# Layer norm, attention and FFN on eight cores: x tiles of groups 8 to 15 turned by DMA, with other rule tables

### Which function is being tuned?

```python
xn = (x - mean(x)) / sqrt(var(x) + 1e-5)          # x is (2, 8192, 1024) fp32
latent = xn @ Wc_down                             # 1024 -> 512
q = (latent @ Wq_up)                              # 16 heads of 64
k, v = split(latent @ Wkv_up)                     # one head of k and v for all
att = softmax(where(causal, q @ k.T / 8, -inf))
s = (att @ v) @ Wc_proj
g = silu(silu(xn @ wg.T) * (xn @ wu.T) @ wd.T)    # int weights / 127, hidden 3072
out = x + s * g
```

### What does the change do?

For groups 8 to 15 the normalised tile is turned by a transposing DMA from `xn` to `xnT` on SyncE's queue, 32 transfers in all. The eight PE transposes of such a tile, the PSUM bank that they fill and the DVE copy out of it are gone. The DMA waits for the tile, for the V matmuls of the group before and for GpSimd's copy of that group's own rows. The plan counts it as a transfer of 512 KB with a weight of 2. The rule tables have other numbers in nearly every column, those of the early slots too.

```diff
--- before.py
+++ after.py
@@ -39,6 +39,7 @@
 NPASS = 4
 LB = NG - 4
 PRO = 4
+TURN = 8
 SCALE3 = 0.25 * SIG ** 3
 INF = 1e18
 PE_WORK = 1191e3
@@ -51,17 +52,17 @@
 SIDE = -1173.0
 AVB = 6
 RULE = {
-    "near": [4000.0, INF, INF, INF, INF, 5000.0, 5000.0, 5000.0, 5000.0, 4000.0, 2500.0, 3459.0, 3459.0, 3459.0, 3459.0, 2000.0],
-    "third": [285.0, 400.0, 400.0, 100.0, 100.0, 100.0, 285.0, 400.0, 400.0, 400.0, 600.0, 285.0, 285.0, 200.0, 200.0, 200.0],
-    "second": [285.0, 285.0, 285.0, 285.0, 285.0, 285.0, 350.0, 350.0, 350.0, 200.0, 200.0, 285.0, 285.0, 200.0, 200.0, 200.0],
-    "spare": [30000.0, 30000.0, -1318.0, -INF, 60000.0, 60000.0, 60000.0, 60000.0, -1318.0, -20000.0, -20000.0, -20000.0, -INF, -1318.0, -1318.0, -20000.0],
-    "av": [150.0, 0.0, 0.0, 0.0, 150.0, 70.0, 40.0, 40.0, 40.0, 40.0, 0.0, 70.0, 0.0, 0.0, 40.0, 150.0],
-    "keep": [7, 3, 4, 4, 4, 4, 4, 4, 7, 4, 4, 4, 4, 4, 6, 4],
-    "lazy": [150.0, 40.0, 80.0, -100.0, 40.0, 150.0, -200.0, 80.0, 0.0, 0.0, 0.0, 40.0, 0.0, -200.0, -200.0, 40.0],
-    "work": [-19.0, -19.0, -100.0, -19.0, -19.0, -19.0, -19.0, 40.0, 40.0, 40.0, 40.0, -100.0, 40.0, -100.0, -19.0, -19.0],
-    "m_x": [0.0, 500.0, 1000.0, 1000.0, 1000.0, 1000.0, 2000.0, 2000.0, 500.0, 500.0, 500.0, 500.0, 1000.0, 4500.0, 4500.0, 4500.0],
-    "m_w": [0.0, 0.0, 0.0, 2500.0, 0.0, 0.0, 0.0, 0.0, 700.0, 0.0, 0.0, 0.0, 0.0, 300.0, 300.0, 2500.0],
-    "m_e": [0.0, 0.0, 0.0, 0.0, 0.0, 500.0, 500.0, 500.0, 500.0, 500.0, 3000.0, 500.0, 500.0, 500.0, 1500.0, 1500.0],
+    "near": [INF, INF, INF, 6000.0, 500.0, 3000.0, 2000.0, 2000.0, 1000.0, 2000.0, 3459.0, 500.0, 2000.0, 4000.0, 500.0, 0.0],
+    "third": [800.0, 400.0, 400.0, 400.0, 400.0, 400.0, 400.0, 400.0, 400.0, 200.0, 200.0, 400.0, 600.0, 0.0, 800.0, 285.0],
+    "second": [350.0, 285.0, 285.0, 350.0, 285.0, 285.0, 285.0, 350.0, 285.0, 200.0, 200.0, 285.0, 285.0, 200.0, 350.0, 450.0],
+    "spare": [60000.0, 10000.0, 10000.0, -1318.0, -20000.0, -20000.0, -20000.0, -20000.0, -20000.0, -20000.0, -20000.0, -INF, -60000.0, -60000.0, -60000.0, -1318.0],
+    "av": [150.0, 70.0, 0.0, 40.0, 70.0, 70.0, 70.0, 40.0, 70.0, 70.0, 0.0, 0.0, 70.0, 70.0, 70.0, 70.0],
+    "keep": [2, 5, 7, 7, 5, 5, 5, 5, 5, 4, 4, 4, 4, 4, 5, 4],
+    "lazy": [-200.0, 0.0, -100.0, -100.0, 80.0, 80.0, 80.0, -200.0, 0.0, 40.0, 0.0, 40.0, -100.0, -100.0, -100.0, -100.0],
+    "work": [-200.0, -200.0, -200.0, -200.0, -19.0, -19.0, 100.0, -100.0, -19.0, 100.0, 40.0, -19.0, -19.0, -19.0, -19.0, 100.0],
+    "m_x": [2000.0, 500.0, 3000.0, 3000.0, 3000.0, 3000.0, 1000.0, 3000.0, 2000.0, 2000.0, 2000.0, 2000.0, 4500.0, 2000.0, 4500.0, 4500.0],
+    "m_w": [300.0, 300.0, 300.0, 1500.0, 2500.0, 2500.0, 700.0, 300.0, 0.0, 2500.0, 2500.0, 2500.0, 300.0, 2500.0, 2500.0, 2500.0],
+    "m_e": [1500.0, 3000.0, 3000.0, 500.0, 500.0, 500.0, 500.0, 500.0, 500.0, 3000.0, 500.0, 500.0, 500.0, 500.0, 500.0, 500.0],
 }
 
 
@@ -355,6 +356,13 @@
         evs = []
         for jj in range(4):
             j = 4 * g + jj
+            if g >= TURN:
+                yield lambda: ready(xn_tok.get(j), *[ev for ev in xnT_free[0] if ev is not None])
+                ev = p.load("sync", ("xT", j), 512, f"xd{jj}", [xn_tok[j]] + xnT_free[0], row=2)
+                p.at["xnT", j] = xn_free[j % 4] = ev
+                tp_done.add(j)
+                evs.append(ev)
+                continue
             yield lambda: max(ready(xn_tok.get(j), t_id), bank_t())
             b, fr = take(("xT", j))
             mm = pe(("xT", j), 56.0 * DK, [xn_tok[j], t_id] + fr, f"fill{b}")
@@ -1850,6 +1858,14 @@
                 q = step[1]
                 sp.wait_ge(*point(p.before["xo_last", q]))
                 s_eng.dma_start(xo_last[:, q, :], xo_d[(LB + q) * 128:(LB + q + 1) * 128, :]).then_inc(S[f"x{q}"], 16)
+            elif kind == "xT":
+                j = step[1]
+                g = j // 4
+                sp.wait_ge(*at("xn", j))
+                sp.wait_ge(*at("V", g - 1))
+                sp.wait_ge(*at("own", g - 1))
+                s_eng.dma_start(xnT[:, :, j % 4 * 128:(j % 4 + 1) * 128], xn[:, j % 4, :],
+                                transpose=True).then_inc(S[f"xd{j % 4}"], 16)
             elif kind == "hold":
                 sp.wait_ge(*at(*step[1]))
             elif kind == "ident":
```

### What does the profiler show before the change?

One profiled execution on the slowest core, in us unless ns is written; L12 is line 12 of the kernel. 1 busy time (PEld: TensorE's weight loads), 2 busy tenths in 40 slices (PEclk: granted clock), 3 DMA queues, 4 the chain that ended last, 5 costly groups with the idle time before them and its releaser, 6 DMA issues.

```text
span 1385.7 us, 46280 instructions; the slowest of 8 cores (1374.1 to 1385.7 us)
## 1 busy us (share of the span) xinstructions
PE 1331.7 (96%) x18080; PEld 795.7 (57%) x18080; DVE 644.7 (47%) x1140; ACT 1173.0 (85%) x1239; POOL 336.6 (24%) x429
## 2 busy tenths in 40 slices
PE   3879999999899999999999999999999999999998
PEld 3546566566565655655656556555655555555554
DVE  5868887685554552633523343333413333333124
ACT  3346677778989799898999899899899999999996
POOL 3425354333342421211213231100103210000020
PEclk9999999999999999999999999999999999999999
DMA  9887666778656373321333242122134312221111
GB/s 208 183 149 179 174 178 154 172 217 220 155 141 206 132 199 109 108 77 59 113 130 117 73 142 70 55 78 77 48 116 140 129 63 68 74 76 48 48 70 61
DMA packets 64499, 166.83 MB, mean 120 GB/s; under 512 B 7520, under 2 KB 13920, under 8 KB 64288
## 3 DMA queue, kind: packets, MB, share of 16 engines
q1 hardware_dynamic: 51552, 128.88, 28.2%
q0 software_dynamic: 12736, 35.00, 13.9%
HBM read 157.70 MB, written 33.55 MB: 138 GB/s over the span
## 4 chain that ended last, share of the span: by engine, by line
PE 86%; DMA 6%; DVE 4%; issue 3%; POOL 1%; ACT 1%; SPq 0%; DVEq 0%; POOLq 0%; ACTq 0%
PE ps L1207 22%; PE ps L1193 20%; PE ps L1178 19%; PE ps L1221 12%; PE ps L1340 4%; DMA xt<-xb 3%; DMA wq_sb<-wq 2%; PE ps L1263 2%; PE ps L1288 2%; PE ps L1252 2%; PE ps L1302 2%; PE ps L1270 1%; DMA h_sb<-xb 1%; DMA wdr<-wd 1%; PE ps L1329 1%
## 5 line engine op out<-in xcount | busy, mean ns | idle before, releaser
L1410 ACT ACTIVATE p_sb<-ps,nbias 128x1024 bf16<-128x1024 f32 (+1 forms) x1024 | 1058.4, 1135 | 112.3 <-PE ps L1178 103.1
L1207 PE MATMUL ps<-own_f,wgu_sb 128*128 128x512 bf16 x1536 | 390.2, 380 | 7.1 <-DVE h_sb L1676 3.1
L1193 PEld LDWEIGHTS ps<-vaug,p_sb 128*128 128x128 bf16 x8192 | 304.1, 97 | 124.4 <-issue 65.6
L1193 PE MATMUL ps<-vaug,p_sb 128*128 128x65 bf16 x8192 | 352.5, 193 | 2.4 <-DVE p_sb L1598 1.4
L1178 PE MATMUL ps<-qT,kT 64*128 64x256 bf16 (+2 forms) x4352 | 326.5, 268 | 3.4 <-issue 1.1
L1178 PEld LDWEIGHTS ps<-qT,kT 64*128 64x128 bf16 x4352 | 164.0, 94 | 177.1 <-issue 150.8
L1793 POOL TENSOR_TENSOR p_sb<-p_sb,mask_sb 128x512 bf16<-128x512 bf16 x60 | 70.1, 1169 | 596.6 <-ACT p_sb L1410 596.5
L1221 PE MATMUL ps<-wdr,h_sb 128*128 128x512 bf16 x768 | 203.0, 380 | 3.3 <-DMA wdr<-wd 2.3
L1207 PEld LDWEIGHTS ps<-own_f,wgu_sb 128*128 128x128 bf16 x1536 | 126.6, 97 | 134.0 <-issue 33.4
L1655 DVE COPY g_sb<-ps 128x512 f32<-128x512 f32 x96 | 66.2, 689 | 186.8 <-PE ps L1207 186.6
L1417 ACT ACTIVATE t_sb<-g_sb 128x512 f32<-128x512 f32 x96 | 61.6, 642 | 52.6 <-DVE g_sb L1655 52.2
(11 more groups left out here) (112 smaller groups left out, 976.2 us busy)
## 6 DMA issues: line engine op xcount, KB each, us to landing
wgu_sb<-wgub SPq DMA_DIRECT2D x64, 512.0 KB, 3.2
xt<-xb SPq DMA_DIRECT2D x57, 512.0 KB, 7.3
wdr<-wdb SPq DMA_DIRECT2D x72, 256.0 KB, 4.2
wgu_sb<-wgu POOLq DMA_DIRECT2D x32, 512.0 KB, 7.7
wgub<-wgu_sb SPq DMA_DIRECT2D x24, 512.0 KB, 7.3
out<-acc_sb POOLq DMA_DIRECT2D x28, 256.0 KB, 3.1
wdr<-wd POOLq DMA_DIRECT2D x24, 256.0 KB, 8.3
wdb<-wdr SPq DMA_DIRECT2D x24, 256.0 KB, 7.3
```

Source lines behind the costliest of these rows:

```text
L1193: mm = eng.matmul(ps[:, c:c + 65], pv[:, blk * 128:(blk + 1) * 128], vaug[:, t + tt, 0:65], start=first and i == 0, stop=last and tt == 1, ...
L1207: mm = eng.matmul(bank(b), wgu[:, s, a, k, :], own_f[:, :, k, :], start=k == 0, stop=k == DK - 1)
L1410: act_eng.activation(dst, src, AF.Exp, bias=nbias[:, e % 2, hg // 2:hg // 2 + 1], scale=0.125).then_inc(S["exp"])
```

### What were the times without the change?

| | before |
| --- | --- |
| median of 3 runs | 1388.12 us |
| the profiled execution: its own time, span of its slowest core (core 7) | 1387.3 us, 1385.7 us |
| spans of the 8 cores | 1374.1 to 1385.7 us |
| PE busy | 1331.7 us (96%) |
| ACT busy | 1173.0 us (85%) |
| DVE busy | 644.7 us (47%) |
| POOL busy | 336.6 us (24%) |
| SyncE's queue | 128.88 MB, 28.2% of 16 DMA engines' span |
| chain that ended last | PE 86%, DMA 6%, DVE 4%, issue 3% |
| granted TensorE clock, mean of core 7 | 0.998 |
| turning an x tile on PE (L1252) | 544 matmuls of 128x128, 41.9 us busy |
| copy of a turned tile (L1498) | 58 on DVE, median 0.681 us; 6 on ACT (L1444), 1.024 us |

### What did the forecast say?

It took TensorE as the bound where the change acts, 98.9 to 99.97 us busy of every 100 from 400 us on. 1388.1 - 14.3 + 3 (weights) + 2 (ScalarE) = 1378.8, stated as 1378 us, 8 in 10 between 1363 and 1393.

### Faster or slower?

Run time went up by 1.1%.

| | before | changed |
| --- | --- | --- |
| median, us | 1388.12 | 1403.75 (1401.64 to 1404.76, 4 runs) |
| ratio to before, 95% interval | | 1.0111 [1.0099, 1.0124] |
| profiled execution: its own time, span of its slowest core | 1387.3, 1385.7 (core 7) | 1404.71, 1403.2 (core 5) |
| spans of the 8 cores | 1374.1 to 1385.7 | 1380.7 to 1403.2 |
| PE, ACT, DVE busy | 1331.7, 1173.0, 644.7 | 1327.4, 1169.4, 628.4 |

The change made the kernel 1.1% slower, where a gain was forecast. Executions in the slow state, where one die shows a lower clock, are left out of every ratio, and each experiment's ratio is against the kernel before as timed beside it (1388.3 to 1389.6 us), so that a ratio need not be the quotient of the medians shown.

A forecast was written before the change was run, and what follows sets the result against it.

The forecast's parts named there:

- 14.3 us off TensorE: Middle, from 400 us on: 32 tiles' turns at 0.447 us each leave a saturated TensorE, shortening the run by 14.3 us.
- 3 us back for late weights: Weight loads on SyncE's queue: a few short waits, 2 to 4 us in all, entered as 3 us.
- 2 us for ScalarE: End of the run: ScalarE's full stretches hold back perhaps another 1 to 3 us, entered as 2 us.
- The other rule tables reorder everything: Whole kernel's order: the changed tables reorder everything, with nothing put on them either way.
- I estimate 3 to 6 us for a transposing one: SyncE's queue: each 256 KB transposing transfer lands in 3 to 6 us, against 2.4 us for a plain one.
- The DMA share of 26 to 55%: DMA engines in the stretches shown: 26 to 55% busy, stated beside the estimate for the transposing transfers.
- The way to the other side: SyncE's queue: slow transposing DMAs or their waits delay weights, 1 us TensorE idle per turn, about 1406 us; slower 0.20.

### Why was the prediction wrong?

It had three terms: 14.3 us off TensorE, counted in full because TensorE is 99% busy there; 3 us back for late weights; 2 us for ScalarE. That made 1378 us; it came to 1403.75 us.

- The step that failed first is "32 tiles are 14.3 us, all of it inside the saturated stretch". A TensorE that the records call 99% busy was taken as the one bound. With 7 of 8 transposes left out and the order of before kept (12.5 us of TensorE work), the kernel took 1388.28 us, ratio 0.9994 [0.9984, 1.0003]. In one group of four turns 1.56 us of matmuls went and 0.48 us was won, because the next matmuls ran into ScalarE's exps and a reduction on VectorE. With 12.7 us of exp left out on ScalarE instead, the kernel took 1387.25 us, and with both left out 1387.86 us, 0.9993 [0.9974, 1.0012]. So neither engine's work in that part set the time of the slowest core. Even the cores at full clock (a mean of 0.999 or more) won only 3.5 us for the 25 us, and the slowest core was each time one with a lower clock. That the other engines, bound to the order by semaphores, take up what one gives is what that one group shows; what holds the slowest core as a whole stays open. The reading was off too: it rests on stretches from 400 us on, while twelve of the 32 turns lay between 282 and 350 us before the change (core 7), and TensorE was busy for 93.9 of the 100 us from 300 us.
- "The other rule tables reorder everything; ... I put nothing on them" was the second miss. The new order with the turning reduced to a DMA of 4 KB, so with TensorE's and VectorE's work gone and nearly nothing in its place, took 1395.24 us, 1.0046 [1.0028, 1.0064]. That is 6 us of the loss, and the place to which the expected gain went. On a core with full clock ScalarE had done 9.1 us less of its work by 800 us than before, 5.0 us of it lost ahead of 300 us; but that core ended only 2.0 us later. Of the core times of the kernel before about half were at full clock, of those with the new order 7 of 32. How the 6 us divide between the order and the clock isn't shown.
- "I estimate 3 to 6 us for a transposing one" held in the median (4.7 us) and failed where it mattered: the slowest took 29.4 us on the slowest core. The DMA share of 26 to 55% was read from stretches at 400 us and later (the row of the first 100 us beside them has 88%), and the first twelve transfers of the changed kernel are issued between 289 and 408 us (core 5). From 285 to 440 us the DMA engines were 70% busy already before the change (core 3) and GpSimd's casting weight loads run there. With plain copies for groups 8 to 10 and transposing DMAs for the rest the kernel took 1395.93 us, 1.0048 [1.0029, 1.0067]; with transposing ones for all, 1403.75 us, 1.0111 [1.0099, 1.0124]. So twelve transfers cost 8.7 us. The same bytes in as many packets, untransposed throughout, took 1394.19 us, so it is the mode.
- The term "a few short weight waits, 2 to 4 us" stands for all that the transfers would cost, and they cost 8.7 us by another path than late weights: TensorE's waits for `wd` were 2.3 us before and 2.4 us with the change (slowest cores; 4.5 us on core 6), as the pages before and after show:

```profile
L1221 PE MATMUL ps<-wdr,h_sb 128*128 128x512 bf16 x768 | 203.0, 380 | 3.3 <-DMA wdr<-wd 2.3
...
L1229 PE MATMUL ps<-wdr,h_sb 128*128 128x512 bf16 x768 | 203.6, 381 | 2.8 <-DMA wdr<-wd 2.4
```

- The way to the other side that it gave, slow transfers holding SyncE's queue, 1406 us, is near the measured time by luck: it was priced as 1 us for each of 32 turns with the weights late. In fact 20 turns cost nothing, and what TensorE met on the worst cores was mostly one stall, of 1.8 to 12.5 us near 337 us, in which it waited for its own instructions: the 16 KB block of them that ends the stall on the slowest core began 21.9 us behind the one before, and TensorE went on 1.5 us after it had landed. Then came a lower clock: 0.57 and 0.75 granted in the two 10 us stretches from 340 us on core 5.

The Trainium skill, "Advanced Engine Details and Errata", section "X-Bar Transpose (TRN2)", says that "TRN2 transpose DMAs are as fast as regular DMAs". Where the DMA engines had room this case agrees: between 400 and 900 us on core 5 the transposing ones of the changed kernel landed in 3.8 us (median), those of the kernel with plain copies up to group 10 in 4.6 us, and the plain copies of the one without transposing DMAs in 3.5 us. Beside the casting loads it doesn't: on core 5 the engines moved 182 GB/s against 261 GB/s with plain copies in the same 30 us.

The main cause, outright: the work taken off TensorE was worth nothing in time (0.06% for 12.5 us, within noise), the order made for the change costs 0.46%, and the transposing DMAs of groups 8 to 10 beside the weight loads cost another 0.63%; together 1.1%. The stall near 337 us is at the same instruction in the changed kernel and its three variants (4 KB, plain copies, plain copies up to group 10), on 31 of 32 cores, for 1.5 to 3.4 us with the 4 KB transfers and up to 12.5 us with transposing ones. In all of these stalls TensorE goes on 1.0 to 1.6 us (once 2.3 us) behind the end of a block of its instruction stream. Open is how the transposing DMAs delay that block, and how much of the 8.7 us is this stall with its lower clock: core 6 took 1399.3 us with two stalls of 2.3 and 3.4 us.

### What carries over to other kernels?

A TensorE that is 99% busy in the records need not be what ends the time: before counting work off it in full, leave the work out with the order unchanged and time that, which takes one run. Where an engine stops and no semaphore holds it, look in the DMA records for its instruction queue. Place a transposing DMA by the DMA load of the very stretch in which it runs, not by the mean; here twelve of 32 made all of the transfers' damage. And where the order is searched together with a change, time the new order with the change's cost taken out, or the two can't be told apart.

### What did the runs show of the hardware?

- A transposing DMA of 256 KB occupies SyncE's queue for 1.28 us at its issue (median of 32, slowest core; up to 15.4 us), where a plain copy of the same shape takes 0.71 us (slowest core of the run with plain copies; up to 8.8 us), in as many packets.
- With transposing DMAs beside casting loads on GpSimd's queue both were slower than with plain copies: the casting loads of 256 KB landed in 20.8 us instead of 10.0, the transposing DMAs themselves in 19.6 us where plain copies took 13.5 (core 5, the worst, 325 to 355 us; on six cores the casting loads took 11.0 to 14.1 us instead of 9.4 to 10.7).
- TensorE's instructions come by DMA too, in blocks of 16 KB, one for about 243 matmuls and weight loads (147 in the changed kernel). When a block came late, TensorE stood for up to 12.5 us with no semaphore wait in the profile, and went on 1.0 to 1.6 us behind the end of the block (30 of 31 stalls).
- After 12.5 us of stall TensorE's clock was granted at 0.57 and then 0.75 for two stretches of 10 us, and eight score matmuls took 0.97 us instead of 0.54, so that the stall cost more than its length. The mean clock over cores and runs was 0.998 before, 0.9965 with plain copies and 0.9947 with the transposing DMAs.
- Taking 25 us of work out of the two busiest engines, with the order kept, left the slowest core's time unchanged; the cores at full clock won 3.5 us.
